# Two-layer token tower with routed experts: the full-row weights of a block come by transfers of the SP queue instead of VectorE copies

## What was changed

The function `full_weights` moves from VectorE to the SP queue. There it reads the block's owner, waits until the matmuls that read the buffer are done (the same wait as before), and starts a transfer from SBUF to SBUF of the same 128 x 2 x F numbers: 512 KB per block in layer 0 and 384 KB in layer 1. Each of the two buffers has its own semaphore, which a transfer raises by 16. TensorE waits for that. In layer 0 the loads of the next layer's weights stand in the SP queue behind the first two of these transfers.

```diff
@@ -1370,8 +1370,9 @@
         g = sb("g", [P, 2, F])
         y = sb("y", [P, 2, D])
         (x_ps, xt_done, half_done, gate_ps, silu_done, up_ps, g_done, y_ps, y_done,
-         w_a_done, w_b_done, tokens_taken) = (new_sem(f"ex{layer}_{n}") for n in (
-             "x_ps", "xt", "half", "gate_ps", "silu", "up_ps", "g", "y_ps", "y", "w_a", "w_b", "tokens_taken"))
+         w_b_done, tokens_taken) = (new_sem(f"ex{layer}_{n}") for n in (
+             "x_ps", "xt", "half", "gate_ps", "silu", "up_ps", "g", "y_ps", "y", "w_b", "tokens_taken"))
+        w_a_done = [new_sem(f"ex{layer}_w_a{u}") for u in range(2)]
         x_landed = [new_sem(f"ex{layer}_x_landed{u}", start=0) for u in range(2)]
         y_scattered = [new_sem(f"ex{layer}_y_scattered{u}", start=0) for u in range(2)]
         if layer == 1:
@@ -1464,12 +1465,26 @@
                 sp.dma_start(out[c * CHUNK:(c + 1) * CHUNK, :].rearrange("(t p) d -> p t d", p=P),
                              s.h[:, c * CT:(c + 1) * CT, :]).then_inc(out_stored, 16)
 
+            def full_weights(k, u):
+
+                e = sp.value_load(s.owner[0:1, bass.ds(2 * k + u, 1)], min_val=0, max_val=E - 1)
+                if not isinstance(k, int) or k > 0:
+                    sp.wait_ge(up_ps, START + 2 * (k - 1) + u + 1)
+                sp.dma_start(w_a[:, u], up_a[:, :, bass.ds(e, 1), :].rearrange("p w o f -> p w (o f)")
+                             ).then_inc(w_a_done[u], 16)
+
             s.semaphores.make_ready(sp)
+            sp.wait_ge(s.experts_loaded, START + 16 * s.n_expert_loads)
+            for u in range(2):
+                full_weights(0, u)
             if layer == 0:
                 for dst, src in s.relu_loads(a):
                     sp.dma_start(dst, src).then_inc(s.relu_weights, 16)
                 for dst, src in s.out_loads(a, 1):
                     sp.dma_start(dst, src).then_inc(s.out_weights, 16)
+            with sp.Fori(1, PAIRS) as k:
+                for u in range(2):
+                    full_weights(k, u)
             if layer == 1:
                 for u in range(2):
                     sp.wait_ge(y_scattered[u], 16 * PAIRS)
@@ -1530,19 +1545,9 @@
                 nc.vector.tensor_copy(to_rows[:, u:u + 1], s.slot_rows[:, bass.ds(2 * k + u, 1)]).then_inc(y_done, 1)
                 nc.vector.tensor_copy(y[:, u, :], ps[:, PS_Y + u, 0:D]).then_inc(y_done, 1)
 
-            def full_weights(k, u):
-
-                e = dve.value_load(s.owner[0:1, bass.ds(2 * k + u, 1)], min_val=0, max_val=E - 1)
-                if not isinstance(k, int) or k > 0:
-                    dve.wait_ge(up_ps, START + 2 * (k - 1) + u + 1)
-                nc.vector.tensor_copy(w_a[:, u], up_a[:, :, bass.ds(e, 1), :].rearrange("p w o f -> p w (o f)")
-                                      ).then_inc(w_a_done, 1)
-
-            def step(k, following):
+            def step(k):
                 for u in range(2):
                     product(k, u)
-                    if following:
-                        full_weights(k + 1, u)
                 for u in range(2):
                     take_y(k, u)
 
@@ -1578,13 +1583,9 @@
                 shared_product(nc, dve, s, n)
             for c in range(SHARED_IN_ROUTE, SHARED_AHEAD) if layer == 1 else ():
                 shared_add(nc, dve, s, c)
-            dve.wait_ge(s.experts_loaded, START + 16 * s.n_expert_loads)
-            for u in range(2):
-                full_weights(0, u)
-            step(0, True)
-            with dve.Fori(1, PAIRS - 1) as k:
-                step(k, True)
-            step(PAIRS - 1, False)
+            step(0)
+            with dve.Fori(1, PAIRS) as k:
+                step(k)
             chunks_mixed = 0
             FIRST_MIX = 2
             for n in behind:
@@ -1646,7 +1647,7 @@
 
             def full_rows(k):
                 for u in range(2):
-                    pe.wait_ge(w_a_done, START + 2 * k + u + 1)
+                    pe.wait_ge(w_a_done[u], START + 16 * (k + 1))
                     for v, bank, done in ((0, PS_GATE, gate_ps), (1, PS_UP, up_ps)):
                         for c in range(FC):
                             last = nc.tensor.matmul(ps[:, bank + u, c * P:(c + 1) * P], w_a[:, u, v, c * P:(c + 1) * P],
@@ -2422,7 +2423,7 @@
 
 
 def experts_names(layer):
-    names = [f"ex{layer}_{n}" for n in ("x_ps", "xt", "half", "gate_ps", "silu", "up_ps", "g", "y_ps", "y", "w_a",
+    names = [f"ex{layer}_{n}" for n in ("x_ps", "xt", "half", "gate_ps", "silu", "up_ps", "g", "y_ps", "y", "w_a0", "w_a1",
                                         "w_b", "tokens_taken")]
     if layer == 1:
         names += numbered("ex_landed", 4) + ["ex_mixed", "ex_out_stored", "ex_mixing", "ex_gates"]
```

## What the kernel has to compute

```python
# layer 0, top 1
for e in range(8):
    mask = (max_ind == e)[:, None]
    xe = jnp.where(mask, x, 0.0)
    oe = silu(xe @ w1[e]) * (xe @ w2[e]) @ w3[e]
    out = out + jnp.where(mask, oe, 0.0)
out = out.astype(bfloat16) * max_prob
# layer 1, top 2
_, top_idx = jax.lax.top_k(scores + expert_bias, 2)
for wg, wu, wd, c in experts:            # c: the token's share, 0 where not chosen
    acc = acc + c[:, None] * (silu(xf @ wg.T) * (xf @ wu.T) @ wd.T)
out = acc + swiglu(xf, sg, su, sd)
```

## The kernel as it stood

| | |
|---|---|
| median of 3 runs | 1722.39 us (1721.13 to 1724.77) |
| the profiled execution's own time | 1719.16 us |
| its span | 1717.5 us |
| TensorE busy | 1508.4 us, 88% |
| VectorE busy | 1095.7 us, 64% |
| ScalarE busy | 640.7 us, 37% |
| GpSimd busy | 440.8 us, 26% |
| copies of full-row weights, VectorE, L1538 | 112, 83.0 us |

### Its profile

One profiled execution on the slowest core, in us unless ns is written; L12 is line 12 of the kernel. 1 busy time (PEld: TensorE's weight loads), 2 busy tenths in 40 slices (PEclk: granted clock), 3 DMA queues, 4 the chain that ended last, 5 costly groups with the idle time before them and its releaser, 6 DMA issues. The chain is left out here.

```text
span 1717.5 us, 32385 instructions
## 1 busy us (share of the span) xinstructions
PE 1508.4 (88%) x10604; PEld 905.4 (53%) x10605; DVE 1095.7 (64%) x2439; ACT 640.7 (37%) x947; POOL 440.8 (26%) x521
## 2 busy tenths in 40 slices
PE   5779999999999999684999858999989599999887
PEld 2421222222222222573999825767775378888874
DVE  5988999999899991375444365565434734444337
ACT  3412776677777778222212121211223311221111
POOL 6661000000000000101566450000001346666650
PEclk9865999999999999885999978998889799999999
DMA  2550111011111100811111130000005111111117
GB/s 81 159 170 6 29 35 35 20 34 37 37 37 37 38 2 1 238 56 42 46 46 44 39 94 1 11 10 20 10 19 125 54 31 49 52 52 51 48 42 223
DMA packets 67227, 92.88 MB, mean 54 GB/s; under 512 B 12245, under 2 KB 52376, under 8 KB 66120
## 3 DMA queue, kind: packets, MB, share of 16 engines
q1 hardware_dynamic: 54856, 66.67, 13.5%
q0 software_dynamic: 12288, 25.18, 5.2%
HBM read 61.82 MB, written 29.98 MB: 53 GB/s over the span
## 5 line engine op out<-in xcount | busy, mean ns | idle before, releaser
L585 DVE TENSOR_REDUCE sa_half_max<-psum 128x1 f32<-128x512 f32 x768 | 490.9, 685 | 35.4 <-PE psum L690 29.7
L642 ACT ACTIVATE sa_probs<-psum 128x1024 f32<-128x1024 f32 x384 | 371.9, 1021 | 136.5 <-PE psum L680 135.5
L680 PE MATMUL psum<-q_stack,k_stack 97*128 97x512 bf16 (+1 forms) x768 | 205.8, 387 | 8.3 <-ACT sa_probs L642 6.3
L713 PE MATMUL psum<-sa_probs,sa_v_ext 128*32 128x512 f32 x1536 | 207.2, 612 | 0.6 <-ACT sa_probs L642 0.6
L690 PE MATMUL psum<-k_stack,q_stack 64*128 64x512 bf16 x768 | 182.9, 413 | 9.2 <-PEq L185 8.5
L690 PEld LDWEIGHTS psum<-k_stack,q_stack 64*128 64x128 bf16 x768 | 41.1, 93 | 269.6 <-DVE sa_half_max L585 154.7
L1652 PE MATMUL psum<-ex_xt,ex_w_a 128*128 128x128 f32 x1504 | 178.3, 276 | 0.0
L1652 PEld LDWEIGHTS psum<-ex_xt,ex_w_a 128*128 128x128 f32 x1504 | 176.2, 193 | 0.4 <-issue 0.4
L1497 ACT ACTIVATE ex_silu<-psum 128x384 f32<-128x384 f32 (+1 forms) x112 | 59.3, 529 | 288.8 <-PE psum L1652 288.8
L1662 PE MATMUL psum<-w_e_down,ex_g 128*128 x752 | 146.0, 334 | 0.0
L1435 POOL DMA_INDIRECT y_rows<-ex_y,ex_to_rows x112 | 111.4, 995 | 91.2 <-DMA y_rows<-ex_y,ex_to_rows 61.1
(11 more groups left out here) (293 smaller groups left out, 2018.4 us busy)
## 6 DMA issues: line engine op xcount, KB each, us to landing
q_stack<-qk_parts SPq DMA_DIRECT2D x144, 64.0 KB, 2.1
k_stack<-qk_parts SPq DMA_DIRECT2D x144, 64.0 KB, 2.1
attn<-y_rows SPq DMA_DIRECT2D x24, 384.0 KB, 4.4
qk_parts<-qk_split SPq DMA_DIRECT2D x16, 384.0 KB, 3.0
x_tokens<-x SPq DMA_DIRECT2D x16, 384.0 KB, 2.6
qk_parts<-qk_split SPq DMA_DIRECT2D x16, 192.0 KB, 4.0
w_e_down<-e_down SPq DMA_DIRECT2D x1, 3072.0 KB, 33.3
out<-h SPq DMA_DIRECT2D x8, 384.0 KB, 4.3
```

The lines of the kernel that those rows point to most:

```text
L585: nc.vector.tensor_reduce(half_max[:, g, hd, qt, half:half + 1], slot, AX.X, ALU.max).then_inc(ring_free[r], 1)
L642: nc.scalar.activation(probs[:, st % 2, 2 * pair:2 * pair + 2, :], ps[:, 2 * pair:2 * pair + 2, :], ACT.Exp, scale=SCALE0).then_inc(exp_do ...
L680: last = nc.tensor.matmul(ps[:, hd, :], kst[rows, g, hd, kt * P:(kt + 1) * P], qst[rows, g, hd, half * HALF:(half + 1) * HALF], start=True ...
L713: last = nc.tensor.matmul(ps[hd * W:(hd + 1) * W, OUT, :], v_ext[:, g, kt, hd, :], probs[:, st % 2, hd, :], start=(kt == 0), stop=(kt == T ...
```

## Measured

The kernel now needs 1.2% more time.

The changed kernel takes 1742.78 us (median of 4 runs, 1735.26 to 1748.53), against 1721.76 us before (median of 4, 1719.9 to 1724.77): a ratio of 1.0118, 95% interval [1.0074, 1.0162]. It is slower by 21 us, 1.2%. The profiled execution is the slowest of the four.

A forecast was written before the change was run, and what follows sets the result against it. The prediction took GpSimd, held by the first scatter's landing, to bound the second layer's loop and TensorE the first's. 1722 us plus 18 us of contention, with 0 for the first layer, gave 1740 us, range 1716 to 1785 us.

The forecast's parts named there:

- Who sets the pace: Second layer's loop of block pairs: GpSimd, stopped by the first block's scatter landing; first layer's loop: TensorE, busy 150.00 of 150.00 us.
- 7.86 us per pair: Second layer's loop: time per pair of blocks, from 28 pairs in 220 us.
- VectorE's copies bring nothing when they go: Removing 0.78 us of VectorE work per block (L1538) brings nothing by itself; nobody on the pace-setting cycle waits for it.
- The weights are there in time, with two microseconds to spare: Second layer: buffer wanted again about 6.4 us after it is free; 384 KB transfers landed in 2.6 and 4.4 us.
- The cost of contention: Second layer: transfers share 16 DMA engines with second gather and first scatter; 0.5 us more per pair, 36 pairs, +18 us.
- The first layer costs nothing: First layer's loop: GpSimd has idle time, so it stays at TensorE's pace; 0 us.
- The way to the other side: Second layer: landing unharmed, GpSimd's share 0.2 us shorter per pair, 7 us less, 1715 us; faster by over 0.2%: 0.14.

## Looking back

### Why the prediction was right, and in what it was off

The forecast was 1740 us and 1742.78 us were measured. The wait that grows, the engine that sets the pace and the contention behind it are what the runs showed; the size of the cost was a guess, and the reason given for the first layer was not the one that the trace shows.

- The main cause of the slower kernel: in the second expert layer the two weight transfers of a pair, 384 KB each, fill the 16 DMA engines (busy share up to 1.08, 403 GB/s) just when the first block's scatter wants them, and GpSimd, which sets the pace there, waits for that scatter to land. In steady pairs the landing (from the end of the scatter's instruction to the next scatter) grew from 2.14 us to about 2.75 and the pair from 7.68 us to about 8.3; the stage grew by 17.6 us. With the same transfers merely added to the kernel before, read by nobody, it took 1738.88 us instead of 1722.06; with the changed kernel's transfers held back until the scatter had landed it took 1724.78 us. So it is the moment of the transfers that costs, not their bytes.
- Who sets the pace: GpSimd in the second layer's loop, TensorE in the first. Right. GpSimd waited for TensorE for 0.4 us in 26 pairs of the second before it took the next tokens, and TensorE was busy for 150.00 of 150.00 us in the first. The forecast's 7.86 us per pair (220 us by 28) was rough: a steady pair of the kernel before took 7.68 us. Nothing in its sum hung on that.
- VectorE's copies bring nothing when they go. Right: with no fills at all after the first pair the kernel took 1722.36 us, ratio 1.0016 [0.9995, 1.0038].
- The weights are there in time, with two microseconds to spare. Right: TensorE had 0.0 us idle before the full-row matmuls in the second layer's loop, and 0.6 us in 22 pairs when the transfers waited for the scatter. In one pair the engines were through with the weights by about 1504.6 us and TensorE began with them at 1506.96.
- The cost of contention, forecast as 0.5 us in each of 36 pairs, 18 us. It was a guess at a size, worked out from no row, and it was 0.6 us in the steady pairs and 17.6 us over the stage, 0.49 us per pair. That the total came so near was luck.
- The first layer costs nothing. The number was right (1723.54 us with transfers in the first layer alone, ratio 1.0009), the reason only partly: the forecast gave idle time on GpSimd. The trace shows that there was nothing to absorb. The full-row matmuls begin later against the scatter in that layer (0.9 us after its start, where in the second layer it is 2.5 us ahead of it), and a buffer comes free only behind them. In one pair the bytes of the scatter went at 907.3 to 907.8 us and those of the weights from about 909.8 us, and the landing stayed at 2.14 us. GpSimd did have idle time, 1.1 us in a pair in which it waited for TensorE; whether that would have taken up a longer landing no run shows.
- The way to the other side, GpSimd's part of the pair getting shorter without VectorE beside it: the copies it meant did get shorter, 0.95 us instead of 1.15 for two, but they lie inside the wait for the scatter, so they shorten nothing.
- Of the median's 21 us, 17.6 us are found in the stage of the profiled execution. The other 3.4 us are less than the spread between executions of one kernel (1717.84 to 1729.11 us for that of before in 25 runs) and have no cause that the runs show. The profiled execution itself, the slowest of four, had lost 9.2 us ahead of the first changed instruction, at a lower granted clock of TensorE (0.90 against 0.93 from 600 to 760 us); what cost them stays open.

On what happens when both are in flight the Trainium skill ("DMA: Bandwidth & Descriptors", section "Issuing engines are not separate DMA queues") says that DMAs issued by different engines run on the same 16 DMA engines and interleave. The trace agrees: the SP queue's transfers brought the share to 1.08 and GpSimd's scatter landed 0.6 us later in the steady pairs. The same page of the Trainium skill (section "Queues, rings and completion order") says that an engine alternates between its queues a whole packet at a time. No run here shows the order of single packets; that the scatter is delayed by 0.6 us and not by the whole 2.5 us of full engines fits with it.

### What to carry to other kernels

Before work is moved from an engine to a DMA queue, ask whether anybody waits for that engine; here nobody did, and 77 us of saved VectorE time were worth nothing that could be measured. Then lay the new transfers beside the small transfers that somebody does wait for, in windows of half a microsecond: the mean DMA share didn't tell here (0.48 in the first layer's loop cost nothing, 0.42 in the second's cost 17.6 us), the share at that moment did. If they meet, try to hold the large transfer back until the small one has landed, if its reader can bear the delay; that one wait gave back 18 of the 21 us here.

### What the runs showed of the hardware

- A transfer of 384 KB from SBUF to SBUF fills the DMA engines: over 2.5 us with two of them, and the scatter's 98 KB among them, the engines moved 261 to 403 GB/s at a share of 0.72 to 1.08. In a half microsecond that the weights had to themselves (transfers held back) it was 375 GB/s at 1.03.
- A scatter of 98 KB beside them landed later, but by 0.4 to 0.6 us and not by their whole 2.5 us.
- In the first layer's loop such traffic cost the compute engines nothing that could be measured: the pair stayed at 8.79 us with 163 GB/s beside it instead of 43.
- The copies that VectorE and GpSimd had made side by side ran faster apart: GpSimd's of the half-row weights took 504 ns without VectorE's copy beside them and 601 ns on average before. In the kernel with the traffic alone the two copies happened not to overlap, and took 504 and 560 ns (VectorE's 784 ns before).
